# A fused four-layer kernel: first load split, layer 3's convolution inputs turned on VectorE, last chunk summed in two steps

### Which function is being tuned?

```python
# layer 0: per-batch mixed 1x1 weights from attention over 8 experts, then a linear layer plus 16 rank-16 updates
att = softmax(gelu(gelu(cond @ W0 + b0) @ W1 + b1) @ W2 + b2)
x = x + (einsum('boi,bih->boh', att @ weight, x) + att @ bias_k) @ W.T + bias + low_rank(...)
# layer 1: grouped convolution of 9 taps (4 groups), a context bias, then top-2 routed low-rank experts
x = x + experts(conv(x, weight, groups=4, padding=4) + (cond @ c_weight.T)[:, :, None] + fside)
# layer 2: attention-mixed weights as in layer 0, a linear layer and one LoRA adapter per batch
x = x + ffn2(mixed(x))
# layer 3: grouped convolution and context bias as in layer 1, then 512 -> 2048 -> 512
y = conv(x, weight, groups=4, padding=4) + (cond @ c_weight.T)[:, :, None] + fside
x = x + gelu(y @ inter_w + inter_b) @ output_w + output_b
```

### What was edited?

The first load keeps only what the hidden layers need; the rest goes into a second load, and the first merge load is cut in two. TensorE makes the attention product before the merge. Layer 3's inputs are turned by one VectorE instruction for each half, which transposes 32x32 blocks from the residual into windows of 32 positions; each window's neighbours are copied by ScalarE (before) and VectorE (after), and GpSimd's splits of the later pieces wait for VectorE's edge copies. The window's ends are cleared by GpSimd. The last output chunk's first 14 steps are evicted early, and its last two steps are summed in two banks, one for each half.

```diff
-    ("b1_2", 1), ("W2_0", MK), ("W2_2", MK), ("b2", 2 * MK), ("in_tile", T), ("place", P),
-    ("coef", ER), ("scal", ER), ("cw", 2 * C), ("cw_group", 2 * G), ("cw_pick", QP), ("fside", G))
+    ("b1_2", 1), ("W2_0", MK), ("W2_2", MK), ("b2", 2 * MK), ("coef", ER), ("scal", ER))
+SECOND, SECOND_W = columns(
+    ("in_tile", T), ("place", P), ("cw1", C), ("cw3", C), ("cw_group", G), ("cw_pick", QP), ("fside1", G), ("fside3", 1))
...
+        win3 = merge[:, 0:HB * G * (QP + 2)].rearrange("p (n m) -> p n m", m=QP + 2)
+        conv_pre1 = conv_pre[:].rearrange("p h (q g m) -> p h q g m", q=HT, g=G)
+        conv_pre3 = conv_pre[:].rearrange("p h (b m) -> p h b m", b=HB)
...
             load("first", first[:])
-            load("merge0", merge[:, 0:MERGE["A0"].stop])
+            load("merge0", merge[:, 0:MERGE["A0"].start + 2 * P])
+            load("merge0b", merge[:, MERGE["A0"].start + 2 * P:MERGE["A0"].stop])
+            load("second", second[:])
             load("merge1", merge[:, MERGE["Bf1"].start:])
             load("mix_a", mix_a[:])
...
+            load("band3", band3_pack[:])
...
+            pool.wait_ge(loaded["second"], 16)
+            nc.gpsimd.tensor_copy(
+                cw3_tiled[:].rearrange("p (g s o) -> p g s o", g=G, s=S),
+                second[:, SECOND["cw3"]].rearrange("p (g o) -> p g o", g=G).unsqueeze(2)
+                .to_broadcast([P, G, S, CG])).then_inc(cw3_ready, 1)
...
-            pool.wait_ge(midT_lo, HALVES)
-            for n in range(down_piece(0), PIECES):
+
+            pool.wait_ge(feat_done, HALVES)
+            pool.wait_ge(piece_split, up_piece(0))
+            for n, (part, end) in enumerate(((0, 0), (NB - 1, QP + 1))):
+                nc.gpsimd.memset(win3[part * QP:(part + 1) * QP, :, end:end + 1], 0.0).then_inc(ends_filled, 1)
+                pool.wait_ge(ends_filled, n + 1)
+            pool.wait_ge(edge_after, 1)
+            piece_low(down_piece(0))
+            pool.wait_ge(edge_after, HALVES)
+            for n in range(up_piece(1), PIECES):
                 piece_low(n)
...
             hidden_layer(0, lambda s: condT)
-            product(psum[0:2 * C, PB + 1, 0:B], first[:, FIRST["cw"]], condT).then_inc(ctx_made, 1)
             keep_warm(2)
             pe.wait_ge(h_gelu, 1)
             hidden_layer(1, lambda s: h0[:, s, :])
+            do_attention()
+            merge_rank(0, range(1))
+            pe.wait_ge(loaded["second"], 16)
+            product(psum[0:C, PB + 1, 0:B], second[:, SECOND["cw1"]], condT).then_inc(ctx_made, 1)
+            merge_rank(0, range(1, 2))
+            pe.wait_ge(att_ready, 1)
+            product(psum[:, PB, 0:T * 2 * MK], second[0:B, SECOND["place"]],
+                    att_tiles[:].rearrange("p t n k -> p (t n k)")).then_inc(att_placed, 1)
             do_context()
-            merge_rank(0, range(1))
-            do_attention()
-            merge_rank(0, range(1, 3))
-            pe.wait_ge(att_ready, 1)
-            product(psum[:, PB, 0:T * 2 * MK], first[0:B, FIRST["place"]],
-                    att_tiles[:].rearrange("p t n k -> p (t n k)")).then_inc(att_placed, 1)
-            merge_rank(0, range(3, S))
+            merge_rank(0, range(2, S))
             merge_rank(1, range(S))
             pe.wait_ge(bias_split, 1)
-            pe.wait_ge(ctx_kept, 1)
+            pe.wait_ge(ctx_kept, 2)
...
+            def do_conv3(h):
+
+                pe.wait_ge(ends_filled, 2)
+                pe.wait_ge(blocks_turned, h + 1)
+                pe.wait_ge(edge_before, h + 1)
+                pe.wait_ge(edge_after, h + 1)
+                for d in range(SHIFTS):
+                    for g in range(G):
+                        for i in range(NB):
+                            at, to = slice(i * QP, (i + 1) * QP), slice(g * QP, (g + 1) * QP)
+                            last = product(conv3_ps(h)[to, i], band3[at, d, g, :],
+                                           win3[at].rearrange("p (b g) m -> p b g m", g=G)[:, :, g, d:d + QP],
+                                           d == 0, d == SHIFTS - 1)
+                last.then_inc(convolved, 1)
...
+            def do_back3(q):
+
+                pe.wait_ge(conv_based, T + (q + 1 if q < HT else T))
+                to = back_ps(1, q).rearrange("p s (j g c) -> p j g s c", j=NB, g=G)
+                for j in range(NB):
+                    last = nc.tensor.transpose(to[:, j], conv_pre3[:, q // HT, q % HT * NB + j], ident)
                 last.then_inc(conv_turned, 1)
...
             do_mid_mix(0)
-            do_mix2(0, range(S))
+            do_mix2(0, range(HT))
             do_z(2)
             do_adapters(0)
             pe.wait_ge(midT_masked, 1)
-            do_z(3, (0,))
-            do_turn(1, 0)
-            do_z(3, (1,))
-            do_conv(1, 0)
+            do_z(3)
+            pe.wait_ge(z_kept, HT + 1)
+            do_mix2(1, (0,))
+            pe.wait_ge(loaded["band3"], 16)
+            do_conv3(0)
             do_mid_mix(1)
-            do_mix2(1, range(S))
+            do_mix2(1, (1,))
             pe.wait_ge(midT_masked, HALVES)
-            do_back(1, 0)
-            do_back(1, 1)
+            do_back3(0)
+            do_back3(1)
             do_adapters(1)
 
 
...
-                                   f == FK - 1 and n == 2)
+                                   f == (FK - 3 if s == S - 1 else FK - 1) and n == 2)
                 return last
 
+            def do_last(h):
+
+                n = 0
+                for f in (FK - 2, FK - 1):
+                    w = {k: x[down_piece(GROUPS - 1) % SPLIT_SLOTS][:, f % FG, (S - 1) * P:] for k, x in piece.items()}
+                    for i, j in TERMS:
+                        last = product(last_ps(h), w[i], hid[j][:, f % HID_SLOTS, half(h)], n == 0, n == 5)
+                        n += 1
+                return last
+
...
-            do_up(0, 0)
-            do_up(1, 0)
-            do_turn(1, 1)
-            do_up(2, 0, TERMS[:2])
-            do_conv(1, 1)
-            do_up(2, 0, TERMS[2:])
-            do_up(3, 0, TERMS[:2])
-            do_back(1, 2)
-            do_back(1, 3)
-            do_up(3, 0, TERMS[2:])
+            for f in range(AHEAD - 1):
+                do_up(f, 0)
+            do_conv3(1)
+            do_up(AHEAD - 1, 0, TERMS[:2])
+            do_back3(2)
+            do_back3(3)
+            do_up(AHEAD - 1, 0, TERMS[2:])
...
-            for s in range(S):
+            for s in range(S - 1):
                 do_down(FK - 2, s)
                 do_down(FK - 1, s).then_inc(summed, 1)
+            for h in range(HALVES):
+                do_last(h).then_inc(summed, 1)
...
+            def edges_before(h):
+
+                act.wait_ge(blocks_turned, h + 1)
+                for i in range(1, NB):
+                    last = nc.scalar.copy(win3[i * QP:(i + 1) * QP, :, 0], win3[(i - 1) * QP:i * QP, :, QP])
+                last.then_inc(edge_before, 1)
...
+            act.wait_ge(loaded["merge1"], 16)
+            act.wait_ge(bf0_scaled, 1)
+            nc.scalar.mul(rank_out[1], rank_out[1], scale[:, 1:2]).then_inc(bf1_scaled, 1)
...
             keep_z(2)
-            keep_win(1, 0)
-            keep_win(1, 1)
+            edges_before(0)
             keep_z(3)
             split_midT(1)
             conv3_high(0)
             conv3_high(1)
-            piece_high(up_piece(1))
-            keep_win(1, 2)
-            keep_win(1, 3)
+            piece_high(up_piece(1), range(2))
+            edges_before(1)
+            piece_high(up_piece(1), range(2, S))
...
             mixed_biases()
+            bias_by_row()
             add_low_rank(0)
-            bias_by_row()
...
+            def add_context3(q):
+                dve.wait_ge(convolved, HALVES + q // HT + 1)
+                part = slice(q % HT * NB, (q % HT + 1) * NB)
+                nc.vector.tensor_tensor(conv_pre3[:, q // HT, part].rearrange("p b (i m) -> p i b m", i=NB),
+                                        conv3_ps(q // HT)[:, :, part],
+                                        ctxb3[:, quad(q)].unsqueeze(1).unsqueeze(3).to_broadcast([P, NB, NB, QP]),
+                                        ALU.add).then_inc(conv_based, 1)
+
+            def turn_blocks(h):
+
+                dve.wait_ge(x3_done, S * (h + 1))
+                if h == 0:
+                    dve.wait_ge(feat_done, HALVES)
+                else:
+                    dve.wait_ge(convolved, HALVES + 1)
+                nc.vector.transpose(win3[:, :, 1:QP + 1],
+                                    res[:, h * HB:(h + 1) * HB].rearrange("p b g s c -> p (b g) (s c)"))\
+                    .then_inc(blocks_turned, 1)
+
+            def edges_after(h):
+
+                dve.wait_ge(blocks_turned, h + 1)
+                for i in range(NB - 1):
+                    last = nc.vector.tensor_copy(win3[i * QP:(i + 1) * QP, :, QP + 1], win3[(i + 1) * QP:(i + 2) * QP, :, 1])
+                last.then_inc(edge_after, 1)
...
             x3(0)
```

(117 more changed lines are left out.)

95 lines of the change are left out of this document (49 added, 46 removed).

### What does the profiler show before the change?

The page is one execution under the profiler, slowest core; times in us unless marked ns, Lnnn a source line. Parts: engine busy times, 40 slices in busy tenths (PEclk is TensorE's granted clock), DMA queues, the critical chain, the costliest instruction groups (busy, mean ns, idle before and its releaser), DMA issues.

```text
span 172.0 us, 3073 instructions; the slowest of 8 cores (168.8 to 172.0 us)
## 1 busy us (share of the span) xinstructions
PE 166.1 (97%) x1293; PEld 140.4 (82%) x1293; DVE 65.5 (38%) x143; ACT 66.9 (39%) x122; POOL 58.9 (34%) x60
## 2 busy tenths in 40 slices
PE   7999999999899999999999999999999999999991
PEld 7933699978689999799898888888888888888880
DVE  0435895625888693272342410111101111011142
ACT  3140275344366353163158364073550733203300
POOL 5000005999652000059707519065190550000000
PEclk9999999999999999999999999999999999999998
DMA  5999983300524200001660140702400000000024
GB/s 137 239 312 289 323 296 103 149 4 6 160 88 149 97 0 4 4 0 25 234 234 4 36 208 0 244 0 46 202 0 0 0 0 0 4 0 0 0 82 162
DMA packets 3965, 16.51 MB, mean 96 GB/s; under 512 B 496, under 2 KB 1008, under 8 KB 2800
## 3 DMA queue, kind: packets, MB, share of 16 engines
q1 hardware_dynamic: 3600, 15.93, 28.5%
q10 hardware_dynamic: 352, 0.40, 0.7%
HBM read 15.27 MB, written 1.05 MB: 95 GB/s over the span
## 4 chain that ended last, share of the span: by engine, by line
PE 94%; ACT 3%; DVE 1%; issue 0%; DVEq 0%; POOL 0%; POOLq 0%
PE psum L430 91%; PE psum L515 2%; PE psum L539 1%; ACT turned_hi L789 1%; ACT turned_hi L801 1%; ACT windows L760 1%; ACT merge_pack L776 1%; DVE residual L1051 0%; PE psum L573 0%; DVE rows L1142 0%; DVEq L100 0%; POOL ones L374 0%; POOL windows L376 0%; POOLq L1266 0%
## 5 line engine op out<-in xcount | busy, mean ns | idle before, releaser
L397 POOL TENSOR_TENSOR piece_lo<-piece_raw,piece_hi 128x512 fp32r<-128x512 f32 x36 | 45.8, 1305 | 55.4 <-ACT piece_hi L772 31.5
L1137 DVE TENSOR_TENSOR hidden_lo<-scratch,hidden_hi 128x512 fp32r<-128x512 f32 x16 | 12.4, 774 | 63.0 <-ACT hidden_hi L875 63.0
L870 ACT ACTIVATE scratch<-psum,later_pack 128x512 f32<-128x512 f32 x16 | 11.0, 689 | 43.7 <-PE psum L430 43.6
L430 PE MATMUL psum<-hidden_hi,piece_hi 128*128 128x512 f32 x64 | 24.9, 389 | 0.0
L430 PE MATMUL psum<-hidden_hi,piece_lo 128*128 128x512 f32 x64 | 24.9, 389 | 0.0
L430 PE MATMUL psum<-hidden_lo,piece_hi 128*128 128x512 f32 x64 | 24.9, 389 | 0.0
L430 PE MATMUL psum<-turned_hi,piece_hi 128*128 128x256 f32 (+1 forms) x112 | 23.3, 330 | 0.3 <-ACT turned_hi L801 0.3
L430 PE MATMUL psum<-turned_lo,piece_hi 128*128 128x256 f32 (+1 forms) x112 | 23.5, 332 | 0.0
L430 PE MATMUL psum<-turned_hi,piece_lo 128*128 128x256 f32 (+1 forms) x112 | 23.2, 329 | 0.0
L430 PEld LDWEIGHTS psum<-turned_lo,piece_hi 128*128 128x128 f32 x112 | 17.8, 190 | 2.7 <-issue 0.8
L430 PEld LDWEIGHTS psum<-turned_hi,piece_hi 128*128 128x128 f32 x112 | 17.9, 189 | 2.5 <-ACT turned_hi L801 0.5
(11 more groups left out here) (136 smaller groups left out, 208.5 us busy)
## 6 DMA issues: line engine op xcount, KB each, us to landing
piece_raw<-in_pieces SPq DMA_DIRECT2D x9, 1024.0 KB, 4.9
merge_pack<-in_merge SPq DMA_DIRECT2D x2, 512.0 KB, 7.1
rows<-in_xr SPq DMA_DIRECT2D x2, 512.0 KB, 10.6
piece_raw<-in_w SPq DMA_DIRECT2D x2, 512.0 KB, 11.6
residual<-in_x SPq DMA_DIRECT2D x2, 512.0 KB, 14.2
lora_pack<-in_lora SPq DMA_DIRECT2D x1, 512.0 KB, 18.0
out<-rows SPq DMA_DIRECT2D x2, 256.0 KB, 2.5
first_pack<-in_first SPq DMA_DIRECT2D x1, 404.0 KB, 4.4
```

The costliest lines, as they stand in the source:

```text
L397: last = nc.gpsimd.tensor_tensor(part["lo"], raw[:, n % RAW_SLOTS, q], part["hi"].bitcast(F32), ALU.subtract)
L430: return nc.tensor.matmul(dst, lhsT, rhs, start=start, stop=stop)
L870: nc.scalar.activation(hidden[:, f % 2], up_ps(f), ACT.Gelu_apprx_tanh, bias=later[:, LATER["interb"]][:, f:f + 1]).then_inc(gelu, 1)
L1137: nc.vector.tensor_tensor(hid["lo"][:, slot], hidden[:, f % 2], hid["hi"][:, slot].bitcast(F32), ALU.subtract).then_inc(hid_lo, 1)
```

### How long did it take before?

| | before |
|---|---|
| median of 3 runs | 174.25 us |
| the profiled execution | 173.82 us |
| its span, slowest core (all cores: 168.8 to 172.0) | 172.0 us |
| TensorE (PE) busy | 166.1 us, 97% |
| VectorE (DVE) busy | 65.5 us, 38% |
| ScalarE (ACT) busy | 66.9 us, 39% |
| GpSimd (POOL) busy | 58.9 us, 34% |
| DMA read, written | 15.27 MB, 1.05 MB |
| chain that ended last | PE 94%, ACT 3%, DVE 1% |

### What did the forecast say?

The prediction took TensorE to bound the kernel, its matmuls running nearly without a break. Start 0.5, layer 3 0.2 + 0.5 and end 0.45 sum to 1.65 us of 174.25, so 172.6 us, range 171.4 to 174.0.

### Did it help?

New time over old: 0.9941, so faster.

Over 13 executions of each kernel the ratio to the kernel before is 0.9941, 95% interval 0.9914 to 0.9967: faster, 174.06 us before (median of 13) against about 173.0 us (174.06 x 0.9941).

The account below looks back on a forecast made before the run.

Parts of the forecast that it names:

- The start: Ahead of the mixing matmuls: attention chain free about 2 us earlier, but only the first load's earlier landing carries through, 0.5 us.
- its 19.13 us: Start of layer 0: the time at which the prediction had the mixing matmuls follow the merge's 10 passes in 4.56 us.
- Layer 3: Layer 3's inputs: two groups of eight TensorE transposes go, 1.78 us; gain about 0.2 us in first half, 0.5 in second.
- The wait for the mask in the first half: Layer 3, first half: eight mixing matmuls now precede the convolution, so it waits for masking ending at 74.01; gain about 0.2 us.
- its way to the other side: Layer 3: GpSimd's split slows masking, late transposes and copies idle TensorE 1.5 us more per half; 175.3 us; slower chance 0.08.
- The end: After the last matmul: one half is finished under the other's matmuls, instead of two evictions in a row; gain 0.45 us.

### Why was the prediction right in sign and wrong in its reasons?

The prediction was 172.6 us (171.4 to 174.0), a gain of 1.65 us; the ratio gives a gain of about 1.0 us. The measured time, about 173.0 us, lies in the range, but hardly any of the gain came from where the prediction put it: that the number fits is luck.

**The main cause of the outcome.** In the kernel before, about one core in five (78 of 416 core spans) is late: TensorE's matmuls run at half rate until about 14 us, where the others double at 6.5 us or before, and it ends 3 us later (172.0 us against 169.0 us). With eight cores one such core is nearly always there, at 0.19 in 1 - 0.81^8 = 0.82 of the executions (seen in 45 of 52), and it sets the time. The change moved the context product away from between the first hidden products and the two warm-up products, and no core of the changed kernel was late in 112. That swap alone, in the kernel before, took the late cores to 1 of 96 and the ratio to 0.9946 (0.9920 to 0.9973), against 0.9941 for the whole change; with the changed kernel's start put back there were 21 late cores of 96 and 173.91 us against 173.87 us. The loads were as before in that kernel, so it isn't the smaller first load. That this position decides it is shown; what in it decides isn't, as with the context product issued three times the share was 15 of 96 (0.16) and didn't rise. Nor is it a matter of which cores are counted: with the cores whose recorded clock fell, 109 of 412 core spans before are at least 2.2 us long, 6 of 96 with the swap and 6 of 92 in the changed kernel.

**The start, said to give 0.5 us through a first load that lands earlier.** This step failed. On the two cores compared the ten warm-up products run until about 5.4 us in both kernels, so a smaller load has little to win there. On cores at full rate the mixing begins later, not earlier: at a median of 16.84 us (22 cores with the new start) against 16.08 us (30 cores with the old one). In the new order TensorE waits 0.59 us for the second GELU ahead of the attention product; with that product put back behind the first merge product it waits 0.76 us later on instead, and the mixing starts no earlier (16.82 us on one core, 16.85 us before that swap). The prediction took its rows from the slowest core (its 19.13 us is a weight load; the mixing starts there at 19.46 us) and priced the merge there without asking why its passes ran at two speeds: four in 3.50 us, then ten in 4.56 us. On its neighbour, core 0, all of this was over at 16.09 us and not 19.46 us; that comparison was to be had before the prediction.

**Layer 3, said to give 0.2 us in the first half and 0.5 us in the second.** The wait for the mask in the first half was foreseen, the balance wrong. From the z products to the first down product it is 41.27 us against 41.32 us, so 1.78 us of transposes gave 0.05 us. The first convolution starts as long after the z products as before (20.31 and 20.32 us), as eight mixing matmuls took the transposes' place. From there to the first up product it is 6.64 us against 6.37 us, 0.27 us lost where 0.2 us of gain was forecast: TensorE waits 0.90 us for the mask, more than forecast, since GpSimd's split of a piece now overlaps the masking, whose second step on VectorE takes 0.75 us and not 0.42 us. The prediction named this as its way to the other side and left it out of the sum (its 175.3 us there doesn't follow from its terms: 1.5 us more in each half would give 172.6 + 3.0 = 175.6 us). With GpSimd held back the step was 0.42 us, the wait 0.57 us, and the half gained 0.06 us (6.31 us). In the second half TensorE waits 0.25 us for the context adds; from the first up product to the first down product it is 14.32 us against 14.62 us, 0.3 us and not 0.5 us, and that just pays for what the first half loses.

**The end, said to give 0.45 us.** The last store is issued 0.45 us earlier, as forecast, but with the end changed alone the slowest core's span fell from 172.1 to 171.85 us and the time from 173.87 to 173.66 us: about half of it, and not resolved. From the last store's issue to the end of the span it is 3.3 us (median of 40 profiled cores with the new end) against 2.7 us (24 cores with the old). Why it lands later wasn't tested.

**Left out: 0.56 us lost in layer 1.** From its first convolution to layer 2's z products it is 15.35 us against 14.79 us. The bias rows now come ahead of the first weight update on VectorE, so GpSimd's chain runs about 0.5 us later against TensorE, and one more of VectorE's gate steps has to wait until a GpSimd step ends (0.71 us and not 0.19 us). TensorE waits 0.6 us for the gates at 43.3 us. With the old order back, once together with the old start and once with the new start and GpSimd held in layer 3, the stretch took 14.8 us. The kernel with the old order and GpSimd held, but the new start, ran once, in 171.57 us, with all eight cores at 169.2 to 169.8 us.

So cores at full rate end at 170.3 us in the changed kernel (median) against 169.0 us, mostly by the later start of the mixing (about 0.75 us) and by layer 1 (0.56 us), and the time fell only because the core 3 us behind them is gone.

### What carries over to other kernels?

The time of a program on eight cores is that of the slowest: compare the stages of the slowest core with those of its neighbours before pricing a change from it. Where the same matmul takes twice as long on one core, compare durations and the trace's clock records, not the mean clock, look at what TensorE does around the rise of its rate, and try dense products there. Work taken from the busy engine pays only if nothing else ends last in that stage, and work moved in time on GpSimd can lengthen a VectorE step elsewhere.

### What did the runs show of the hardware?

The mean granted clock doesn't show a late first rise. A core with a mean of 0.997 ran four merge passes in 3.50 us, against 1.98 us on a neighbour; the first clock record of its trace, a rise, stands at 13.94 us, the neighbour's at 6.42 us.

Whether a core's rate rises late depended on one product of 16 columns at about 6 us, ahead of two dense ones: 78 of 416 core spans were late with it there and 15 of 96 with it three times, against 1 of 96 with it behind them and none of 112 in the changed kernel. In the profiled executions the late cores rose at 13.41 to 13.94 us, the others at 3.85 to 7.15 us.

One VectorE transpose of 32x32 blocks over 128x1024 fp32 elements took 1.25 us, and three edge copies of 32x32 elements 0.59 us on VectorE and 0.77 us on ScalarE. A VectorE step of 128x32 elements with two SBUF operands took 0.19 us at the shortest and up to 1.21 us with a GpSimd step under way, ending within 0.1 us of it.
